# Keys, values and beta of a delta-rule attention carried from SBUF to SBUF by sequence and half, in place of a round trip through DRAM

## What was changed

The scratch in DRAM is gone. For each half (m) of keys and of values, and for each sequence b, one transfer goes straight from `Y[z][m][:, b]` (128 partitions x 64 numbers) to 8 partitions of `raw[z]` (16 x 64 numbers each). For beta there is one transfer for each sequence, from 16 partitions x 64 numbers to 16 partitions. SyncE issues 16 transfers for the keys, 16 for the values and 8 for beta, one after the other; the users of the data wait for all of a kind. ScalarE's wait ahead of the squares of the queries, which overwrite the place of `betaT`, is now for beta's arrival and no longer for its arrival in DRAM.

```diff
-                def out_of(z, m):
+                def by_sequence(z, m):
                     sp.wait_ge(silu_done, 2 * z + m + 1)
-                    sp.dma_start(scratch[z, :, m * P:(m + 1) * P, :].rearrange("b c t -> c b t"),
-                                 Y[z][m]).then_inc(y_out[z], 16)
-
-                def back(z):
-                    sp.wait_ge(y_out[z], 32)
-                    sp.dma_start(raw[z], scratch[z].rearrange("b (h d) t -> (b h) d t", d=HD)).then_inc(y_in[z], 16)
-
-                out_of(0, 0)
-                out_of(0, 1)
-                back(0)
-                out_of(1, 0)
-                out_of(1, 1)
-                back(1)
+                    for b in range(B):
+                        at = H * b + HC * m
+                        sp.dma_start(raw[z][at:at + HC], Y[z][m][:, b]).then_inc(y_in[z], 16)
+
+                for z in range(2):
+                    for m in range(DC):
+                        by_sequence(z, m)
                 sp.wait_ge(small_a, 1)
-                sp.dma_start(scratch_beta.rearrange("b h t -> h b t"),
-                             betaT.rearrange("h (b t) -> h b t", b=B)).then_inc(b_out, 16)
-                sp.wait_ge(b_out, 16)
-                sp.dma_start(beta, scratch_beta.rearrange("b h t -> (b h) t")).then_inc(b_in, 16)
+                for b in range(B):
+                    sp.dma_start(beta[H * b:H * (b + 1)], betaT[:, S * b:S * (b + 1)]).then_inc(b_in, 16)
...
-                pool.wait_ge(y_in[1], 16)
-                pool.wait_ge(b_in, 16)
+                pool.wait_ge(y_in[1], 16 * B * DC)
+                pool.wait_ge(b_in, 16 * B)
...
-                act.wait_ge(y_in[0], 16)
+                act.wait_ge(y_in[0], 16 * B * DC)
...
-                act.wait_ge(b_out, 16)
+                act.wait_ge(b_in, 16 * B)
...
-                dve.wait_ge(b_in, 16)
+                dve.wait_ge(b_in, 16 * B)
```

More of the change, by code:

```diff
@@ L111, in perceiver @@
         psf = ps[:].rearrange("p b n -> p (b n)")
-        scratch = nc.dram_tensor("scratch", [2, B, D, S], F32, kind="Internal").ap()
-        scratch_beta = nc.dram_tensor("scratch_beta", [B, H, S], F32, kind="Internal").ap()
         def cut(at, *shape):
@@ L300, in perceiver @@
         first_tap = sem("first_tap")
-        y_out = [sem(f"y_out{z}") for z in range(2)]
         y_in = [sem(f"y_in{z}") for z in range(2)]
         b_ready = sem("b_ready")
-        b_out, b_in = sem("b_out"), sem("b_in")
+        b_in = sem("b_in")
         q_sq, q_sum, q_norm = sem("q_sq"), sem("q_sum"), sem("q_norm")
```

## What the kernel has to compute

```python
q, k, v = x @ Wq.T, x @ Wk.T, x @ Wv.T
beta = sigmoid(x @ Wb.T)                       # one number for each position and head
q, k, v = (silu(short_conv(t, w)) for t, w in ((q, conv_q), (k, conv_k), (v, conv_v)))   # 4 taps
q, k, v = (to_heads(t) for t in (q, k, v))     # (sequence, head, position, 16)
q, k = l2norm(q), l2norm(k)
def step(S, q_t, k_t, v_t, b_t):               # scanned over the 64 positions
    v_new = (v_t - k_t @ S) * b_t
    S = S + outer(k_t, v_new)
    return S, q_t @ S
```

## Where the time went without the edit

| what | value |
| --- | --- |
| median of 3 runs | 670.6 us (667.07 to 672.09) |
| the profiled execution, its own time | 672.13 us |
| its span in the profile | 670.4 us |
| mean granted TensorE clock | 0.89 |
| PE, DVE, ACT, POOL busy | 569.6, 378.9, 251.5, 171.0 us |
| the stretch that the change touches | about 101.9 to 127 us of the span |

### Its profile

How to read it: one execution, slowest core, us unless ns; L and a number is a source line. 1 busy time by engine, 2 the same in 40 slices (tenths; PEclk the granted TensorE clock), 3 DMA queues, 4 the chain that set the end, 5 groups by cost and what they waited for, 6 DMA issues and landing times.

```text
span 670.4 us, 10545 instructions
## 1 busy us (share of the span) xinstructions
PE 569.6 (85%) x4008; PEld 450.6 (67%) x4008; DVE 378.9 (57%) x721; ACT 251.5 (38%) x468; POOL 171.0 (26%) x147
## 2 busy tenths in 40 slices
PE   6999875479899599999999969998888759899996
PEld 5656541356698478888888853667635548798886
DVE  3353337869743654544455556232568663888894
ACT  2232326635401245554454422222143403455552
POOL 1000000566520124444444400000110021454442
PEclk9899978569956679999999978999889956999998
DMA  9867804000100112222222104974000001666750
GB/s 353 365 269 328 357 0 127 2 1 1 49 2 2 48 32 75 82 83 89 94 94 94 63 1 194 401 324 194 1 0 1 1 0 59 209 208 220 245 188 32
DMA packets 16129, 81.95 MB, mean 122 GB/s; under 512 B 5976, under 2 KB 5984, under 8 KB 11488
## 3 DMA queue, kind: packets, MB, share of 16 engines
q1 hardware_dynamic: 16096, 81.49, 32.8%
HBM read 79.88 MB, written 1.61 MB: 122 GB/s over the span
## 4 chain that ended last, share of the span: by engine, by line
PE 51%; issue 19%; DVE 16%; POOL 8%; ACT 4%; DMA 1%; DVEq 0%; POOLq 0%; SPq 0%; ACTq 0%
PE ps L1487 7%; PE ps L1519 5%; PE ps L1605 5%; PE ps L1692 4%; DVE PG L1345 4%; PE ps L1897 3%; POOL WG_L L558 3%; POOL WD_L L562 3%; PE ps L1434 3%; PE ps L1636 3%; PE ps L1885 3%; PE ps L1863 2%; PE ps L1743 2%; PE ps L1508 2%; PE ps L1774 1%
## 5 line engine op out<-in xcount | busy, mean ns | idle before, releaser
L606 POOL TENSOR_TENSOR WE_L<-CTX_T,WE_H 128x2048 fp32r<-128x2048 f32 x11 | 50.9, 4624 | 120.0 <-ACT WE_H L865 120.0
L558 POOL TENSOR_TENSOR WG_L<-big,WG_H 128x1024 fp32r<-128x1024 f32 x17 | 40.8, 2399 | 88.1 <-ACT WG_H L793 88.1
L1171 DVE TENSOR_TENSOR big<-ps,big 128x512 f32<-128x512 f32 x34 | 22.2, 687 | 68.1 <-ACT big L806 68.1
L1692 PE MATMUL ps<-XT_H,WG_H 128*128 128x512 f32 x136 | 54.6, 402 | 4.0 <-POOL WG_L L558 3.0
L1605 PE MATMUL ps<-big,ident 128*128 128x128 f32 x240 | 44.7, 340 | 10.7 <-POOL big L543 10.7
L1692 PE MATMUL ps<-XT_L,WG_H 128*128 128x512 f32 x136 | 53.6, 394 | 0.0
L1692 PE MATMUL ps<-XT_H,WG_L 128*128 128x512 f32 x136 | 53.5, 393 | 0.0
L1519 PE MATMUL ps<-CTX_N,big 128*64 128x256 f32 (+1 forms) x416 | 46.7, 380 | 6.0 <-issue 5.2
L1605 PEld LDWEIGHTS ps<-big,ident 128*128 128x128 f32 x240 | 37.6, 234 | 19.0 <-POOL big L543 18.0
L1487 PE MATMUL ps<-CTX_T,big 128*64 128x512 f32 (+1 forms) x256 | 48.0, 526 | 0.0
L1519 PEld LDWEIGHTS ps<-CTX_N,big 128*64 128x64 f32 (+1 forms) x416 | 35.0, 137 | 15.5 <-issue 7.3
(11 more groups left out here) (296 smaller groups left out, 1284.7 us busy)
## 6 DMA issues: line engine op xcount, KB each, us to landing
CTX_T<-in_w_ffn SPq DMA_DIRECT2D x22, 1024.0 KB, 5.1
CTX_N<-in_ctx_n SPq DMA_DIRECT2D x5, 3328.0 KB, 12.5
CTX_T<-in_ctx_t SPq DMA_DIRECT2D x5, 3202.0 KB, 13.3
big<-in_w_ffn SPq DMA_DIRECT2D x17, 512.0 KB, 4.0
big<-in_w_ffn SPq DMA_DIRECT2D x17, 256.0 KB, 2.6
CTX_N<-in_ctx_n SPq DMA_DIRECT2D x1, 2048.0 KB, 10.2
W<-in_w_small SPq DMA_DIRECT2D x1, 2048.0 KB
CTX_N<-in_ctx_n SPq DMA_DIRECT2D x1, 1280.0 KB, 12.6
```

The source lines that it names most:

```text
L558: pool.tensor_tensor(WG_L[r], WG[r], WG_H[r].bitcast(F32), ALU.subtract).then_inc(wg_low, 1)
L606: pool.tensor_tensor(WE2_L[r], WE2[r], WE2_H[r].bitcast(F32), ALU.subtract).then_inc(we_low, 1)
L1171: dve.tensor_tensor(G[:, m], ps[:, 2 * m + 1], G[:, m], ALU.mult).then_inc(h0_done, 1)
L1692: last = pe.matmul(dst, w, x, start=(k == 0), stop=(k == len(terms) - 1))
```

## On the chip

Change in run time: +2.0%.

The changed kernel takes 682.75 us (681.37 to 685.35, 4 runs) against 669.54 us before (667.07 to 672.09, 4 runs). The ratio is 1.0202, with a 95% interval of 1.015 to 1.0253: slower by about 2%, clear of the noise. Beside a later experiment it took 680.83 us (680.55 to 682.6, 6 runs) against 668.59 us, a ratio of 1.0181 (1.0155 to 1.0207). Ratios leave out runs over 1.5% above the fastest of their kernel, so that where a kernel's runs spread widely, as in the second experiment, the ratio lies under what the medians give.

The account below looks back on a forecast made before the run. The chain through the keys was taken to bound the stretch; a gain of 0.5 us or a loss of 2.1, by VectorE's scaling of beta, was put at +0.8 us on 670.6. Forecast 671.2 us, range 667.5 to 676.0.

Parts of the forecast that it names:

- What bounds the stretch: From about 101.9 to 127 us the chain through the keys sets the end; keys, values and beta only must arrive in time.
- The price of an issue: On SyncE's queue each of 40 transfers takes about 0.42 us; beta issued by 119.2, landing near 121.2, about 2.2 us later.
- The second term: Landing after issue: keys issued by 109.0 land some 2.5 us later; beta issued by 119.2 lands near 121.2.
- The keys: Second half of the keys issued by 109.0 and there at 111.5, still ahead of their use at 112.64.
- The hold on VectorE: Scaling of beta ahead of GpSimd's product: chain gains 0.5 us; held again for 2.99 us: chain loses 2.1.
- The strongest rival: Transfers into only 8 partitions issue at 0.84 us each; kernel about 688 us; chance of all slower by over 1%: 0.10.

Follow-up runs that it names:

- a later experiment: Kernel before with 14 further SBUF to SBUF transfers issued between the read of the values and beta's write: 673.77 us against 668.59, ratio 1.007.
- the second experiment: Kernel before with each of the four writes of keys and values to DRAM cut into eight, 32 issues: 676.41 us against 669.36, ratio 1.0046.

## Review

### Why the prediction was wrong

**The main cause.** The changed kernel is slower because SyncE issues 40 transfers one after the other and beta, which three engines wait for, comes last. Each issue from SBUF to SBUF takes 0.61 us on the queue (0.59 for beta's small ones) and 0.04 to the next, so that from the first, at 101.07, to the end of the last, at 127.31, it takes 26.2 us. Beta is in use at 128.43 in place of 119.04. From the first issue to the first outer product of the recurrence the stage takes 39.8 us in place of 30.3, and this stretch's 9.5 us are most of the 13.2 (12.2 in a second measurement) by which the median grew. With the same route, four wide transfers that leave the exchange of partitions out, and beta by DRAM, the kernel took 668.19 us against 669.36. With all data on the old way and 14 further issues ahead of beta, beta was in use 7.1 us later, the stage took 36.9 us and the kernel 673.77 against 668.59. With the old way and its writes cut into 32 the stage took 35.5 us; the time of 676.41 against 669.36 is not clear of the noise (ratio 1.0046, 0.9999 to 1.0094). With beta issued ahead of the values the stage took 35.3 us and the kernel 676.32, against the 682.75 and 680.83 of the change.

**What bounds the stretch: right.** The prediction said that the end is set by the chain through the keys and that keys, values and beta only have to arrive in time for it. So it was, and beta's arrival, for which VectorE stood idle 8.75 us, took the chain over.

**The price of an issue: the step that failed.** The prediction took 0.42 us for each of the 40, from a single small load out of DRAM that held the queue for 0.40 us. It measured 0.61 and 0.04 to the next, 0.656 us for each of the 40 (26.2 us in all): 40 times 0.236 us are 9.4 us. Beta was forecast near 121.2 and came at 128.43, though the stage had begun 0.85 us earlier. The row that was used as a stand-in was a transfer of another kind. In this stage small writes to DRAM of the same 32 KB issue in 0.43 us, reads from it in 0.33, and what goes from SBUF to SBUF in 0.6. That DRAM alone makes an issue cheap does not hold: in the kernel before, two loads out of DRAM near the start held the queue for 0.60 us. The prediction did not look at these rows:

```profile
2.92 0.60 SPq L385 DMA_DIRECT2D CTX_N<-in_ctx_n  x1
3.56 0.60 SPq L386 DMA_DIRECT2D big<-in_mask  x1
```

What sets the price of one transfer against another was not found. The second term, the time to land after the end of the issue, was put too long, which hid a part of the error: 2.0 us for beta and 2.5 for the keys, against 1.1 (127.31 to 128.41) and 1.9 (111.74 to 113.63).

**The keys: near.** They were forecast 9.6 us after the first issue and were in use after 12.6 (101.07 to 113.63), the same price 16 times, less what they landed sooner. VectorE waited 1.34 us for that; it is hidden behind the later wait for beta.

**The hold on VectorE: its size right, its two cases not.** The prediction left open whether the scaling of beta would come ahead of GpSimd's product (chain 0.5 us shorter) or be held (2.1 us longer), and put its sum halfway. The scaling got in, at 128.43, and nothing was gained: the product behind it was held in its place, 3.37 us against 1.24. Scaling and product together took 3.60 us (128.43 to 132.03) against 3.42 before (119.92 to 123.34), when the scaling was held. So the hold is there in both kernels and adds 0.2 us. In every kernel measured in which VectorE stood waiting for beta the same thing happened: the scaling got in and the product was held, for 3.37 to 3.38 us; it took 1.23 us only where beta was there in time. On this the page "SBUF — State Buffer" of the Trainium skill, section "SBUF: two separate sides", says that the pair of ports which VectorE and GpSimd share is an exclusive lock, held for the whole instruction, also against a VectorE instruction with two inputs in SBUF. The traces agree: the product has two inputs in SBUF and took 3.37 us with GpSimd's product from 128.58 to 130.95 beside it, and 1.23 us in the kernel with wide transfers, where GpSimd was done 2.7 us before.

**The strongest rival: the right direction, another reason.** It said that transfers into only 8 partitions hold the queue for 0.84 us, and gave 688 us. The queue was held longer, but 0.61 us holds for 8 partitions, for 128 (0.609 us, 256 KB) and nearly for 16 (0.59 us, 4 KB). Neither the partitions nor the bytes set it. The prediction gave 0.10 to all that is slower by over 1%, this rival among it. Its own sum rested on one price, although 40 repetitions turn an error of 0.1 us into 4 us. The range, up to 676.0, allowed for 0.12 us.

On many small transfers the page "DMA: Bandwidth & Descriptors" of the Trainium skill, section "Rules for kernel authors", advises to coalesce them into one large one, as under 64 KB one pays mostly overhead. The runs agree: 32 KB pieces took 0.61 us of the queue each, as long as a 256 KB one, and with 32 of them for four wide ones, and eight for beta in place of its way through DRAM, the kernel went from 668.19 us to 682.75.

**What stays open.** The stretch gives 9.5 us, the medians 12.2 to 13.2. The two profiled executions differ by 9.2 (before's, 672.13 us, is the highest of its 4 runs, after's, 681.37, the lowest), so the other 3 us seem to lie in how the rest of the runs of each kernel fall in the stages behind. The windows of the second cross attention and of the head of the last stage (us, PE, PEld, DVE, ACT and POOL busy, PEclk, DMA share, GB/s), of the changed kernel, show them at a granted clock of 0.92 and 0.53, mixes of the two levels of TensorE's clock (0.5 is 1.2 GHz, 1.0 is 2.4 GHz):

```profile
409.30:510.30 101.00, 90.05 (x534) 59.18 (x534) 44.14 (x87) 26.45 (x45) 4.21 (x14) 0.92 0.45 185
553.80:575.80 22.00, 17.96 (x78) 15.59 (x78) 8.97 (x31) 2.27 (x6) 0.00 (x0) 0.53 0.00 0
```

The same work in a kernel in which only the keys go from SBUF to SBUF by sequence runs at 0.97 and 0.60 and takes 6.1 us less:

```profile
401.50:498.70 97.20, 86.27 (x534) 57.68 (x534) 44.09 (x87) 26.45 (x45) 4.21 (x14) 0.97 0.47 192
542.10:561.80 19.70, 15.67 (x78) 14.20 (x78) 8.96 (x31) 2.57 (x7) 0.00 (x0) 0.60 0.00 0
```

The kernel before was profiled with both at the lower clock (0.92 and 0.52), and its 25 runs of one measurement spread from 662.9 to 673.0 us, while ten runs of the changed kernel all lie at 680.55 or above. That fits a change that shifts these stages so that they run at the lower clock every time. It is argued from the spread and was not shown; what in the shift decides it wasn't tried.

### What to carry to other kernels

Count transfers on the queue before bytes: price one issue by a row of the same kind (from and to the same memories), look at the dearest row of the trace as well, multiply, and see what stands last in the queue and who waits for it. A round trip through DRAM in a few wide transfers can be cheaper than a direct way in many small ones, and where many are needed, what the chain needs first goes first. When a price is multiplied by 40, the range must allow for its error 40 times.

### What the runs showed of the hardware beyond that

- SyncE's time for one issue, between transfers with pieces of 256 bytes: 0.61 us from SBUF to SBUF, 0.43 us for the small writes from SBUF to DRAM; reads of the scratch took 0.33, and two loads out of DRAM near the start 0.60. From SBUF to SBUF it is the same for 32 KB and 256 KB. The size of the pieces was not varied.
- TensorE's granted clock in the changed stretch, a mix of its levels of 1.2 and 2.4 GHz (0.5 and 1.0), was 0.70 before and 0.62 after; it stood idle for 21.8 us ahead of the sums of the queries' squares, against 11.3. The recurrence behind it took 94.6 us at 0.73 in one execution of the changed kernel and 96.1 us at 0.71 in the other.
- The small scaling of beta (128x64) took 2.17 us beside GpSimd's product before, and 0.18 to 0.20 us where it began ahead of that product or after its end.
